# Joined attention stage: loads issued in the experts' program, first and last batch normalized by VectorE, one maximum over four banks

**Trace summary.** The page is one execution under the profiler, slowest core; times in us unless marked ns, Lnnn a source line. Parts: engine busy times, 40 slices in busy tenths (PEclk is TensorE's granted clock), DMA queues, the critical chain, the costliest instruction groups (busy, mean ns, idle before and its releaser), DMA issues. The chain is left out here.

```text
span 2137.0 us, 38176 instructions
## 1 busy us (share of the span) xinstructions
PE 1586.4 (74%) x9306; PEld 1037.7 (49%) x9307; DVE 1345.7 (63%) x4455; ACT 851.6 (40%) x1808; POOL 832.6 (39%) x1073
## 2 busy tenths in 40 slices
PE   5978999769999957856565656565654364999994
PEld 4865555536766733433333333333332253676673
DVE  2544444344444423899999999999999815444443
ACT  1214444112222213657574757575755421222222
POOL 1331111025555533243535353535353313555554
PEclk9999999779999977887787778877766576999998
DMA  7500000321221233000000000000030052122123
GB/s 255 164 5 11 11 10 6 129 69 32 32 34 32 33 95 118 6 1 7 1 6 0 6 0 6 0 6 0 6 119 1 1 202 75 32 34 32 32 34 94
DMA packets 68007, 92.88 MB, mean 43 GB/s; under 512 B 8306, under 2 KB 60404, under 8 KB 67380
## 3 DMA queue, kind: packets, MB, share of 16 engines
q1 hardware_dynamic: 45460, 66.19, 9.1%
q0 software_dynamic: 17472, 20.50, 6.1%
q10 hardware_dynamic: 4960, 4.99, 0.8%
HBM read 70.65 MB, written 21.01 MB: 43 GB/s over the span
## 5 line engine op out<-in xcount | busy, mean ns | idle before, releaser
L1455 PE MATMUL c_t<-ident,c_prob 128*128 128x128 f32 x512 | 112.2, 358 | 315.2 <-POOL c_prob L1250 312.7
L1250 POOL TENSOR_TENSOR c_prob<-w_up,c_prob 128x512 f32<-128x512 f32 x128 | 162.6, 1270 | 440.9 <-ACT c_prob L1811 440.9
L1942 DVE MATCH_REPLACE8 w_up<-c_top,w_up 128x256 f32<-128x256 f32 x768 | 308.7, 409 | 0.3 <-issue 0.2
L2471 PE MATMUL e_u<-w_up,e_xgT 128*128 x624 | 285.5, 601 | 1.9 <-DVE e_xgT L2553 1.4
L1938 DVE MAX8 c_top<-w_up 128x8 f32<-128x256 f32 x768 | 286.3, 414 | 0.6 <-DVE c_top L1938 0.3
L2492 PE MATMUL e_yb<-w_down,e_hidT 128*128 x1248 | 282.5, 379 | 1.1 <-DVE e_hidT L2561 1.1
L2492 PEld LDWEIGHTS e_yb<-w_down,e_hidT 128*128 128x128 f32 x1248 | 231.2, 190 | 30.7 <-issue 2.5
L1455 PEld LDWEIGHTS c_t<-ident,c_prob 128*128 128x128 f32 x512 | 72.3, 177 | 357.9 <-POOL c_prob L1250 302.2
L2521 ACT ACTIVATE e_hid<-e_raw 128x512 f32<-128x512 f32 x156 | 98.3, 630 | 275.2 <-DVE e_raw L2573 275.2
L2573 DVE TENSOR_TENSOR e_raw<-e_u,r_bias_up 128x512 f32<-128x512 f32 x156 | 107.9, 691 | 154.3 <-PE e_u L2471 154.3
L1811 ACT ACTIVATE c_prob<-w_up,c_neg_max 128x256 f32<-128x256 f32 x256 | 115.9, 500 | 214.7 <-DVE w_up L1942 214.7
(11 more groups left out here) (322 smaller groups left out, 3022.9 us busy)
## 6 DMA issues: line engine op xcount, KB each, us to landing
w_up<-in_L_up SPq DMA_DIRECT2D x16, 1024.0 KB, 13.9
w_down<-in_L_down SPq DMA_DIRECT2D x16, 1024.0 KB, 12.0
r_bias_up<-in_L_b_up SPq DMA_DIRECT2D x2, 4096.0 KB, 18.7
c_cT<-in_ctxT SPq DMA_DIRECT2D x16, 256.0 KB, 2.7
x_rows<-x_all SPq DMA_DIRECT2D x2, 2048.0 KB, 8.7
sums<-x_all SPq DMA_DIRECT2D x2, 2048.0 KB, 7.7
x_all<-in_x ACTq DMA_DIRECT2D x1, 2048.0 KB, 13.2
e_bias_down<-in_L_b_down SPq DMA_DIRECT2D x2, 1024.0 KB, 4.7
```

What stands on the lines that cost most here:

```text
L1250: nc.gpsimd.tensor_tensor(prob[:, u % 2, :, :], kept[:, u % 2, :, :], prob[:, u % 2, :, :], ALU.subtract).then_inc(c_p_ready, 1)
L1455: last = nc.tensor.transpose(t_bank[:, c:c + P], prob[:, u % 2, h, kt * P:(kt + 1) * P], g.ident[:, :])
L1942: last = nc.vector.match_replace(rest[:, u % 2, h, :], top8[:, u % 2, h, r, :], src[h], NEG)
L2471: last = nc.tensor.matmul(up_bank[c][:, :], xgT[:, k, :], g.w_up[:, bass.ds(at, 512)], start=k == 0, stop=k == KC - 1)
```

**Old kernel.**

| what | value |
|---|---|
| median of three runs | 2138.59 us |
| profiled execution: time / span | 2138.82 / 2137.0 us |
| busy over the span: PE, DVE, ACT, POOL | 1586.4, 1345.7, 851.6, 832.6 us |
| joined stage | about 778 to 1728 us |
| VectorE, busy tenths of the 40 slices | 2544444344444423899999999999999815444443 |
| VectorE, one `max` of 256 elements, one `match_replace` | 414 ns, 409 ns |
| VectorE TENSOR_TENSOR from PSUM, 512 elements and 256 | 691 ns, 425 ns |
| VectorE waiting in the joined body, 870 to 1700 us | 13.4 us for issue, 0.6 us for engines |
| ScalarE's queue: 11 weight loads of the joined stage | issued from 782.07 us on |
| last projection of the last batch on TensorE | ends at 1718.8 us |
| router's first product waiting for its weights | 2.08 us |

**Reference program.**

```python
def _L1_attn_ref(embeddings, w_qkv):            # 16 heads of 16
    q, k, v = ...                               # embeddings @ w_qkv, split
    scores = jnp.einsum('bnqd,bnkd->bnqk', q, k) / jnp.sqrt(jnp.float32(h))
    probs = jax.nn.softmax(scores, axis=-1)
    ctx = jnp.einsum('bnqk,bnkd->bnqd', probs, v)

def _L1_xattn_ref(query, key, value, Wq, bq, Wk, bk, Wv, bv, Wo, bo):   # TOPK 32
    scores = jnp.einsum('bhqd,bhkd->bhqk', q, k) / SCALE
    top_scores, top_idx = jax.lax.top_k(scores, eff_k)
    w = jax.nn.softmax(top_scores, axis=-1)
    out = jnp.einsum('bhqk,bhqkd->bhqd', w, top_v)
    return out @ Wo.T + bo

def _L1_ffn_ref(x, rw1, rb1, rw2, rb2, we1, be1, we2, be2):             # E = 8, K = 2
    logits = jax.nn.silu(xt @ rw1 + rb1) @ rw2 + rb2
    _, idx = jax.lax.top_k(logits, K)
    w = jax.nn.softmax(jnp.where(mask, logits, -jnp.inf), axis=1)
    h = jax.nn.silu(jnp.einsum('nd,edh->enh', xt, we1) + be1[:, None, :])
    eo = jnp.einsum('enh,ehd->end', h, we2) + be2[:, None, :]
    y = xt + jnp.einsum('ne,end->nd', w, eo)

x = _layernorm(x + _L0_ffn_ref(x, ...))         # router of layer 0 without rw1
x = _layernorm(x + _L1_attn_ref(x, ...))
x = _layernorm(x + _L1_xattn_ref(x, ctx_1024, ctx_1024, ...))
x = _layernorm(x + _L1_ffn_ref(x, ...))
```

**Change tried.** Six things, all without a change of the mathematics. (1) The self-attention's weights and the first two batches of `sums` are loaded by SyncE at the end of layer 0's experts' program; the cross-attention's weights move from ScalarE's queue to SyncE's, behind the other rows. (2) In the first batch the reciprocal, the product, the residual and the scaling are VectorE's, and the cross-attention's operand `c_xb` is written straight from the unscaled rows; in the last batch VectorE does the same steps, the output bias is added to the residual ahead of time by GpSimd, and ScalarE's copy of the projection falls away. (3) The four maxima of a quad become one instruction over four banks, which lie in one PSUM tile. (4) Layer 1's router weights are loaded during the joined stage. (5) In both experts' programs the last tile has tiles of its own for its weight and place, gathered three tiles early, and its output goes to `xg`. (6) The experts' programs issue the load of the down bias behind the first gather, and take the first tile before they wait for the biases.

The diff, with the hunks left out that only declare names or pass arguments:

```diff
@@ -1126,7 +1124,8 @@
         bq = core.sb("c1_bq_scaled", [P, KC])
         bk = core.sb("c1_bk_masked", [P, KC, 2])
         c_norm = Norm(core, "c1")
-        banks = [core.ps(f"s1_b{n}") for n in range(PAIRS)]
+        four = core.ps("s1_b", (P, PAIRS * 512))
+        banks = [four[:, n * 512:(n + 1) * 512] for n in range(PAIRS)]
         t_bank, s_o, c_o, j_bank = (core.ps(n) for n in ("c1_t", "s1_o", "c1_o", "s1_j"))
         (s_xb_ready, s_xT_ps, s_xT_ready, s_qk_ps, s_qk_ready, s_v_ps, s_v_ready, s_s_ps, s_max_ready, split,
          pieces_ready, max_ps, maxT_ready, s_t_ps, s_exp_ready, s_av_ps, s_raw_ready, s_token_ps, s_token_ready, s_inverse_ready,
...
@@ -1162,21 +1161,16 @@
                     src = a["ctxT"][bass.ds(j * b_rows, KC * P), :]
                     sp.dma_start(cT[:, :, :], src.rearrange("(k p) s -> p k s", p=P)).then_inc(cT_loaded, 16)
 
-                def load_rows(b):
-                    sp.dma_start(k_rows[:, b, :, :], sums[b * S:(b + 1) * S, :].rearrange("(t p) c -> p t c", p=P))\
-                        .then_inc(k_loaded[b], 16)
-
-                load_rows(0)
-                load_rows(1)
                 load(0)
-                for b in range(2, B):
-                    load_rows(b)
+                load_rows(sp, range(2, B))
+                wc.load(sp)
                 sp.wait_ge(k_done, B)
                 prefetch(sp, "down")
                 with sp.Fori(STEP, last_base + 1, STEP) as j:
                     load(j)
                 sp.wait_ge(s_norm.done, B * STEP)
                 prefetch(sp, "up")
+                prefetch(sp, "router")
 
             @block.gpsimd
             def _(pool):
...
@@ -1272,11 +1266,7 @@
                 split_maxima(0, 1)
                 for pair in range(1, B // 2):
                     combined_rstd(pair)
-                s_normalize(0, 0)
-                s_normalize(0, 1)
-                s_residual(0)
-                scale_rows(s_norm, 0)
-                c_take(0)
+                s_norm.pool_rstd(nc, pool, 0, g.minus_half)
                 pool.wait_ge(k_done, B)
                 split_maxima(STEP, 0)
                 pool.wait_ge(bias_ready, 1)
...
@@ -1316,11 +1306,11 @@
                             split_maxima(n + STEP, 1)
 
                 batches(pool, body)
+                pool.wait_ge(c_xb_ready, B * STEP)
+                nc.gpsimd.tensor_tensor(fold(batch_of(g.x_all, last_base), QT), fold(batch_of(g.x_all, last_base), QT),
+                                        spread(bias[:, :], QT, 1), ALU.add).then_inc(biased, 1)
                 subtract(last_base, UNITS - 1)
-                c_normalize(last_base, 0)
-                c_normalize(last_base, 1)
-                c_residual(last_base)
-                scale_rows(c_norm, last_base)
+                c_norm.pool_rstd(nc, pool, last_base, g.minus_half)
 
             @block.tensor
             def _(pe):
...
@@ -1696,10 +1686,6 @@
 
             @block.scalar
             def _(act):
-                act.wait_ge(k_loaded[1], 16)
-                ws.load(act)
-                wc.load(act)
-
                 def rows_turned(done, xT, ready, j):
                     act.wait_ge(done, j + STEP)
                     nc.scalar.activation(xT, fold(j_bank[:, :], KC), ACT.Copy).then_inc(ready, STEP)
...
@@ -1911,17 +1897,26 @@
                 c_raw_context(last_base, 1)
                 c_token_rows(last_base, 1)
                 c_context(last_base)
-                projected(last_base)
 
             @block.vector
             def _(dve):
+                def normalize(i, m, token_ready, tokens, inverse, inverse_ready, ctx, ctx_ready):
+                    dve.wait_ge(token_ready, i + (m + 1) * HALF)
+                    nc.vector.reciprocal(inverse[:, m, :], fold(tokens[:, :], NH)[:, :, DK]).then_inc(inverse_ready, HALF)
+                    dve.wait_ge(inverse_ready, i + (m + 1) * HALF)
+                    dve.sem_inc(carrier, 1)
+                    nc.vector.tensor_tensor(
+                        ctx[:, :, m * P:(m + 1) * P].rearrange("p t (n c) -> p t n c", c=DK),
+                        tokens[:, :].rearrange("p (t n c) -> p t n c", t=QT, c=WIDE)[:, :, :, 0:DK],
+                        spread(fold(inverse[:, m, :], QT), DK, 3), ALU.mult).then_inc(ctx_ready, HALF)
+
                 def s_maximum(i, m, qt):
                     if qt == 0 and not (isinstance(i, int) and i == 0):
                         dve.wait_ge(pieces_ready, i + (m + 1) * HALF - STEP)
-                    for j in range(PAIRS):
-                        dve.wait_ge(s_s_ps, i + m * HALF + qt * PAIRS + j + 1)
-                        nc.vector.tensor_reduce(neg_max[:, m, qt:2 * QT:QT, j], fold(banks[j][:, :], 2),
-                                                AX.X, ALU.max, negate=True).then_inc(s_max_ready, 1)
+                    dve.wait_ge(s_s_ps, i + m * HALF + (qt + 1) * PAIRS)
+                    nc.vector.tensor_reduce(neg_max[:, m, qt:2 * QT:QT, :].rearrange("p h j -> p j h"),
+                                            four[:, :].rearrange("p (j h s) -> p j h s", j=PAIRS, h=2),
+                                            AX.X, ALU.max, negate=True).then_inc(s_max_ready, PAIRS)
 
                 def select(i, u):
 
...
@@ -1971,9 +1966,21 @@
                 for m in range(KC):
                     last = nc.vector.tensor_scalar(bk[:, m, :], g.pair_mask[:, :], wc.bk[:, m:m + 1], None, ALU.mult)
                 last.then_inc(bk_ready, 1)
+                for m in range(KC):
+                    normalize(0, m, s_token_ready, s_tokens, s_inverse, s_inverse_ready, s_ctx, s_ctx_ready)
+                dve.wait_ge(s_ctx_ready, STEP)
+                nc.vector.tensor_tensor(s_norm.y[:, :, :], s_ctx[:, :, :], fold(batch_of(g.x_all, 0), QT), ALU.add)\
+                    .then_inc(s_norm.summed, STEP)
                 dve.wait_ge(bias_ps, 1)
                 nc.vector.tensor_tensor(bias[:, :], j_bank[:, 0:D], wc.bo[:, :], ALU.add).then_inc(bias_ready, 1)
                 s_norm.vector_moments(nc, dve, 0)
+                dve.wait_ge(s_norm.rstd_ready, STEP)
+                for qt in range(QT):
+                    last = nc.vector.tensor_scalar(c_xb[:, qt, :], s_norm.y[:, qt, :], s_norm.moments[:, qt, 0:1],
+                                                   s_norm.rstd[:, qt:qt + 1], ALU.subtract, ALU.mult)
+                last.then_inc(c_xb_ready, STEP)
+                s_norm.vector_scale(nc, dve, 0, g.x_all)
+                dve.sem_inc(s_norm.scaled, STEP)
                 s_maximum(STEP, 0, 0)
                 s_maximum(STEP, 0, 1)
 
...
@@ -1991,7 +1998,15 @@
                             c_norm.vector_moments(nc, dve, i - STEP)
 
                 batches(dve, body)
+                for m in range(KC):
+                    normalize(last_base, m, c_token_ready, c_tokens, c_inverse, c_inverse_ready, c_ctx, c_ctx_ready)
+                dve.wait_ge(c_tail_ps, B * STEP)
+                dve.wait_ge(c_norm.done, last_base)
+                dve.wait_ge(biased, 1)
+                nc.vector.tensor_tensor(c_norm.y[:, :, :], fold(j_bank[:, :], QT), fold(batch_of(g.x_all, last_base), QT),
+                                        ALU.add).then_inc(c_norm.summed, STEP)
                 c_norm.vector_moments(nc, dve, last_base)
+                c_norm.vector_scale(nc, dve, last_base, g.x_all)
 
 
 def logit_phase(nc, a, g, tag, w, r, top8, index, x_rows, load_rest=None):
...
@@ -2010,7 +2025,8 @@
 
             @block.sync
             def _(sp):
-                w.load(sp)
+                if r.layer == 0:
+                    w.load(sp)
                 sp.dma_start(x_rows.rearrange("(t p) c -> p t c", p=P), fold(g.x_all[:, :], NT))\
                     .then_inc(x_stored, 16)
                 sp.dma_start(r.bias_up[:, :], w.b_up.broadcast_to([P, E * U])).then_inc(r.bias_loaded, 16)
...
@@ -2422,11 +2442,20 @@
                     gather(j + 3)
                     scatter(j)
                     weigh(j + 1)
-                for j in range(ROUTED - 3, ROUTED):
-                    scatter(j)
-                    if j + 1 < ROUTED:
-                        weigh(j + 1)
-                pool.wait_ge(y_stored, ROUTED * 16)
+                nc.gpsimd.tensor_copy(last_which[:, 0:1], r.results[:, last_tile:ROUTED]).then_inc(last_ready, 1)
+                nc.gpsimd.tensor_copy(last_place[:, 0:1], r.targets[:, last_tile:ROUTED]).then_inc(last_ready, 1)
+                pool.wait_ge(last_ready, 2)
+                pool.indirect_dma_start(out=last_weight[:, :], out_offset=None, in_=weight_rows[:, :],
+                                        in_offset=bass.IndirectOffsetOnAxis(ap=last_which[:, 0:1], axis=0))\
+                    .then_inc(last_loaded, 16)
+                scatter(last_tile - 2)
+                weigh(last_tile - 1)
+                scatter(last_tile - 1)
+                pool.wait_ge(y_stored, last_tile * 16)
+                pool.wait_ge(y_ready, ROUTED)
```

(78 more changed lines are left out.)

**Effect.** Change in run time: -0.86%.

The changed kernel takes 2121.99 us, the median of five runs (2115.26 to 2124.88); the kernel before took 2138.59 us. The ratio is 0.9914, with a 95% interval from 0.9893 to 0.9934: faster by 17 us. A later control of the same kernel on the chip of the last two runs gave 0.9897 (0.9877 to 0.9918).

The account below looks back on a forecast made before the run. VectorE was taken to bound the joined stage's body, a serial chain through all engines its ends. Terms 4.0 + 2.7 + 3.6 + 5.5 + 8.3 + 2.0 + 2.0 = 28 us gave 2111 us, between 2104 and 2119.

Parts of the forecast that it names:

- the start's gains: Start of the joined stage: weight gathered early 4.0 us over both layers, rows loaded early 2.7, projection weights already there 3.6.
- the strongest way to slower: Body: VectorE stands still 1.1 us at each of 24 quads, ends give nothing; about 2165 us; chance of slower 0.01.
- The last tile and the hand-over: Last tile's sum to the joined stage's first projection: early weight 2.0 us, early rows 2.7, weights already there 3.6.
- The body: Joined stage's body: one maximum over 2,048 at 2.2 us against 2.44 for four, on 24 quads, gains 5.5 us.
- The last batch: End of the joined stage: reciprocal and product on VectorE save 3.0 us, shorter normalization after the projection 5.3; together 8.3.
- The first batch's normalization: Joined stage, first batch: it ends before TensorE wants it, so moving it brings nothing by itself.
- The router's weights: After the joined stage: the router's weights, waited for 2.08 us, are already there; 2.0 us less.
- The beginnings of the experts' programs: Start of both experts' programs: they begin without waiting for the down bias, some 2.0 us together.

**Why the prediction was wrong about the size.**

**The main cause.** The prediction forecast 28 us (2138.6 to 2111), and 17 were measured (2121.99 us, ratio 0.9914). The missing 11.0 us lie in one stretch, from the joined stage's first projection to its second selection: 86.7 us before, 97.7 us after. The cause is the single maximum over the four banks of a quad of self-attention scores. With every maximum bank by bank again and all else as changed, the stretch took 86.6 us; with the single maximum alone put into the kernel before, 97.2 us; with only the first eight quads bank by bank, 82.4 us. That last kernel took 2112.4 us, ratio 0.9872 (0.9849 to 0.9895), which is where the prediction had put the whole change, but in part by luck: its profiled execution was 4.2 us shorter in the stretch than the other one with the same instructions there, and gained 2.4 us less than the changed kernel in the body.

**How it spends the time.** In the first two batches VectorE has little other work, and scores and maxima hand four banks back and forth. Bank by bank, TensorE refilled one bank while VectorE read the next: idle 0.93 us at a quad of the second batch. With one instruction TensorE waits 2.69 us for the whole read and VectorE 2.43 us for all four products. The longer idle times then cost TensorE its clock: the granted clock over the stretch was 0.78 of full before and 0.67 after, and the quad's products behind the 2.69 us took 2.09 us at the lower of its two levels (1.2 GHz), where the kernel with the idle time filled has 1.14 at the higher (2.4 GHz). Much of the time is lost behind the quads and not at them: the cross-attention's first scores, which no such maximum holds up, took 2.09 us after and 1.14 before. That the clock is more than half of it was shown by filling the idle times with forty transposes that nobody reads, the maxima still single. From the first scores of the second batch to the second selection it was 24.16 us before (clock 0.92), 31.70 after (0.66), and 24.01 and 24.00 in two filled executions (1.00 and 0.99). Bank by bank at a clock of 1.00, in one execution, the same part took 22.58 us. So the alternation as such costs 1.4 us there (24.0 against 22.58), and the other 6.1 of the part's 7.5 us are the lower clock. The other 3.5 us of the 11.0 were lost ahead of that part (62.50 us before, 65.96 after; filled 66.27 and 62.74), and for them the two ways aren't told apart; there the kernel before lost the clock too, 0.72 against 0.68. On one chip the filling brought the stretch from 97.35 to 86.74 us (90.3 in another execution) and the kernel from 2119.64 to 2112.7 us. The Trainium skill describes such a pattern for waits on loads (TensorE: Matmul & The Clock Gate, "HAM oscillation — how this bites in real kernels"): TensorE waits between short bursts of products and starts the next burst at the lower clock. The runs here agree in direction, though the wait is for VectorE: in the first batch a quad's products took 2.09 us after 3.07 us of idle time, and 1.14 after 2.04 where transposes filled a part.

**The step of the prediction that failed** is that the start's gains pass through to the first selections unchanged, with nothing charged for the new maximum there. It counted the quads only in the body, where it gave them 5.5 us of gain, and its one sentence on the stand-still, as the strongest way to slower, put it in the body too, at 24 quads. There it does not occur: of the 26 single maxima from 870 us on only the first two waited for TensorE (5.5 us together), and these two still belong to the start. It occurs at the quads of the first two batches, where VectorE waits for TensorE: a term that had been put at nothing cost 11.0 us. The prediction treated a part as harmless because it shortened VectorE's busy time, and did not walk the stretch in which VectorE is not the bottleneck. That the clock would answer was not considered at all.

**The last tile and the hand-over**: forecast 8.3 us, measured 8.2. The last tile's weight gathered ahead took out the 2.1 us between sum and weighting, the rows loaded in the experts' program reached VectorE 7.9 us after the sum and not 13.0, and the projection no longer waited for weights behind ScalarE's queue. The steps were right and nearly right in size: from the sum's end to the first rows 5.1 us went (forecast 2.0 + 2.7), and from the rows to the projection 3.1 (forecast 3.6). The same 2.0 us came at the end of layer 1.

**The body**: forecast 5.5 us, measured 4.3. The maximum over 2,048 elements took 2.28 us where 2.2 had been estimated against 2.44 for four; a batch fell from 107.5 to 106.8 us, 0.19 us a quad and not 0.23. The mechanism holds (all bank by bank: 107.5 again); the gain was a fifth less than forecast. The estimate also holds a slip: the two durations that the estimate was drawn from, 691 ns for 512 elements and 425 for 256, continued to 2,048 give 2.29 us and not 2.2, which is what was measured, and by them 24 quads would have gained 3.6 us.

**The last batch**: forecast 8.3 us, measured 8.5. Reciprocal and product on VectorE took 0.84 us instead of 3.66 on GpSimd, and addition, statistics, rstd and scaling took 4.0 us from the projection's end, as forecast.

**The first batch's normalization**, said to bring nothing by itself: the stretch with it on VectorE and the maxima bank by bank was as long as before (86.6 against 86.7 us; 82.4 in another execution of the same instructions). That agrees, but as two executions of the same instructions differ by 4.2 us, a small effect would not show.

**The router's weights**: forecast 2.0, measured 3.4 us up to the first logits. The wait of 2.08 us is gone, and the second pair's transposes and products went faster as well (1.06 and 2.74 us before, 0.60 and 1.89 after), which nothing in the change was meant to do.

**The beginnings of the experts' programs**: forecast 1.0 us each. Layer 0's gave 2.4, of which 1.1 came between its first and second tile at a higher granted clock (0.62 from 451 to 459 us before, 0.72 from 449 to 456 after); layer 1's first tile came 1.1 us earlier and its second lost 1.6 again, because the first products met a lower granted clock (0.75 from 1795 to 1802 us before, 0.58 from 1777.5 to 1785.5 us after; first to second tile 6.48 us and 8.07); together 1.9 of 2.0, a sum in which the clock's luck and ill luck nearly cancel.

**What stays open.** With the first eight quads bank by bank a batch in the body took 107.3 to 107.6 us although the single maximum was there, and the gain of 4.3 us shrank to 1.9. No run tells why. How the alternation and the clock share the 3.5 us that were lost before the second batch's first scores is open too: the two filled executions differ by 3.5 us there.

**What to carry to other kernels.**

An instruction that covers several buffers saves its fixed cost only where the engine that issues it is the bottleneck; where two engines hand the buffers to each other, it turns a pipeline into turns, so use it in the steady state and keep the piecewise form in the ramp. Ask of every part of a change in which stretches it also runs, and walk the one in which another engine sets the pace. When a stretch gets longer than the added waits explain, look at TensorE's granted clock before looking for more waits: idle time of TensorE can be paid for again in the work behind it, here some 6 us in a part that had taken 24.

**What the runs showed of the hardware that was not expected.**

A VectorE maximum that read 128 x 2,048 float32 values across four PSUM banks took 2,282 ns, against 682 ns for 512 values, of which eight in a row took 4.87 us, or 2.44 us for four. In the body a batch of four quads became 0.76 us shorter (107.53 to 106.77), 0.19 us a quad or 0.06 us for each of three instructions saved.

Useless work made the kernel faster. Forty float32 transposes of a unit matrix raised the granted clock of an 87 to 97 us stretch from 0.68 to 0.80 and brought the kernel's ratio from 0.9897 down to 0.9870. The Trainium skill (TensorE: Matmul & The Clock Gate, "Part 4: PE-mode transpose") says that transposes do not count as busy for the clock in the same way as products. Here eight of them kept it up where 3.07 us of idle time lost it (1.14 against 2.09 us for the next quad), and in the second batch two executions with them held 0.99 and 1.00 where it had been 0.66, so the traces do not agree for these float32 transposes, which the profile lists as MATMUL.
